# Last cross-attention of a Perceiver pair of layers: maxima over two pieces at a time, and the second half of the queries moved

## The diff under test

Two neighbouring pieces, in neighbouring banks, have their maxima taken by one instruction with two results. Both pieces are read 401 wide (`MAXED`; two of the pieces begin one key earlier, which changes no maximum). In stages 1 to 3 the first piece of a pair waits for all maxima before it; slots hold 4, 4, 4, 2, 2 pieces instead of 4, 3, 3, 3, 3. The second half of the queries is multiplied after the 16 pieces of stage 0 instead of after the fourth, and ScalarE copies it after the row of maxima of stage 0; the order in which the queries are finished changes too.

```diff
-        QUERIES = [(0, 0), (1, 0), (1, 1), (0, 1)]
+        QUERIES = [(half, b) for half in range(2) for b in range(B)]
+        MAXED = [(0, 401), (400, 801), (800, 1201), (1200, J)]
-        SLOT_M = [[4, 3, 3, 3, 3, 0, 0]] * 3 + [[0] * 7]
+        SLOT_M = [[4, 4, 4, 2, 2, 0, 0]] * 3 + [[0] * 7]
...
-                js = slice(*PIECES[i])
+                js = slice(*MAXED[i])
...
                 if g >= (2 if s else 4):
-                    pe.wait_ge(S["E_max"], g - (1 if s else 3))
+                    pe.wait_ge(S["E_max"], g - (n % 2 if s else 3))
...
                 scores_piece(0, n)
-                if n == 3:
-                    queries(1)
+            queries(1)
             maxima_rows(0)
...
-            for half, b in QUERIES:
+            def queries_high(half, b):
                 act.wait_ge(S["E_q_psum"], half + 1)
-                if (half, b) == QUERIES[-1]:
+                if (half, b) == (0, 1):
                     act.wait_ge(S["E_q"], 1)
...
-                if (half, b) == QUERIES[0]:
-                    for n in range(IN_NORM, IN_QUERIES):
-                        act_value(act, n)
...
+            queries_high(0, 0)
+            for n in range(IN_NORM, IN_QUERIES):
+                act_value(act, n)
+            queries_high(0, 1)
             for n in range(IN_QUERIES, len(VALUE_STEPS)):
                 act_value(act, n)
             maxima_rows_out(0)
+            queries_high(1, 0)
+            queries_high(1, 1)
...
-                dve.wait_ge(S["E_qhi"], (1, 3, 3, 4)[QUERIES.index((half, b))])
+                dve.wait_ge(S["E_qhi"], (1, 2, 4, 4)[QUERIES.index((half, b))])
...
-            def max_piece(s, n):
-                g = s * NM + n
-                js = PIECES[n % len(PIECES)]
-                dve.wait_ge(S["E_s_psum"], g + 1)
-                v.tensor_reduce(emx[s % 2][:, n // len(PIECES), n % len(PIECES):n % len(PIECES) + 1],
-                                PS[:, piece_bank(s, n), 0:js[1] - js[0]], AXX, ALU.max, negate=True).then_inc(S["E_max"], 1)
+            def max_pair(s, n):
+                g, w = s * NM + n, MAXED[0][1]
+                dve.wait_ge(S["E_s_psum"], g + 2)
+                v.tensor_reduce(emx[s % 2][:, n // len(PIECES), n % len(PIECES):n % len(PIECES) + 2],
+                                PS[:, piece_bank(s, n):piece_bank(s, n) + 2, 0:w], AXX, ALU.max, negate=True
+                                ).then_inc(S["E_max"], 2)
...
-            for n in range(NM):
-                max_piece(0, n)
+            for n in range(0, NM, 2):
+                max_pair(0, n)
...
-                    for piece in pieces:
-                        max_piece(*piece)
+                    for piece in pieces[::2]:
+                        max_pair(*piece)
```

## What the kernel has to compute

```python
def _L1_xattn_ref(x, context, context_mask, Wq, Wk, Wv, Wo):
    hd = DIM // HEADS                     # 256 // 16
    scale = hd ** (-0.5)
    q = (x @ Wq).reshape(B, N, HEADS, hd).transpose(0, 2, 1, 3)
    k = (context @ Wk).reshape(B, M, HEADS, hd).transpose(0, 2, 1, 3)
    v = (context @ Wv).reshape(B, M, HEADS, hd).transpose(0, 2, 1, 3)
    scores = jnp.einsum('bhid,bhjd->bhij', q, k) * scale
    scores = jnp.where(context_mask[:, None, None, :], scores, max_neg)
    attn = jax.nn.softmax(scores, axis=-1)
    out = jnp.einsum('bhij,bhjd->bhid', attn, v)
    return out.transpose(0, 2, 1, 3).reshape(B, N, DIM) @ Wo
x = x + _L1_xattn_ref(_layernorm(x, axis=-1), ctx_768, mask_BxS2_bf1, L1_xattn_Wq, ...)
```

## Where the time went without the edit

| | |
|---|---|
| time, median of 3 (lowest, highest) | 310.78 us (309.92, 312.89) |
| profiled execution's own time | 309.92 us |
| its span (slowest core; all cores) | 308.1 us (298.2 to 308.1) |
| PE, VectorE, ScalarE busy | 267.4 (87%), 176.1 (57%), 127.0 us (41%) |
| maxima, all 64 | 33.8 us busy, 570 ns each |
| matmuls of the pieces, all 128 | 22.2 us busy, 375 ns each |
| TensorE's mean granted clock, slowest core | 0.917 |

### Profiler output for the unedited kernel

How to read it: one execution, slowest core, us unless ns; L and a number is a source line. 1 busy time by engine, 2 the same in 40 slices (tenths; PEclk the granted TensorE clock), 3 DMA queues, 4 the chain that set the end, 5 groups by cost and what they waited for, 6 DMA issues and landing times.

```text
span 308.1 us, 6555 instructions; the slowest of 8 cores (298.2 to 308.1 us)
## 1 busy us (share of the span) xinstructions
PE 267.4 (87%) x2779; PEld 191.2 (62%) x2779; DVE 176.1 (57%) x368; ACT 127.0 (41%) x245; POOL 77.7 (25%) x125
## 2 busy tenths in 40 slices
PE   7899399989796899898989989598999979968793
PEld 7555145556684646686769875366667739826582
DVE  3999998599982014044527438987885130393203
ACT  4146424768562103544522043255656603267030
POOL 2869994299653000010000130100000000000000
PEclk9999756999999758999999999689999998979977
DMA  6962257000225995699220088200000033000000
GB/s 143 266 207 64 51 151 219 2 1 0 53 65 195 364 203 81 138 217 391 123 102 1 2 354 286 34 2 5 4 3 4 4 113 162 0 2 0 0 2 18
DMA packets 11769, 31.07 MB, mean 101 GB/s; under 512 B 3637, under 2 KB 7737, under 8 KB 10715
## 3 DMA queue, kind: packets, MB, share of 16 engines
q1 hardware_dynamic: 11444, 30.37, 34.1%
q10 hardware_dynamic: 296, 0.28, 0.3%
HBM read 25.38 MB, written 0.13 MB: 83 GB/s over the span
## 4 chain that ended last, share of the span: by engine, by line
PE 56%; DVE 21%; DMA 8%; issue 6%; ACT 6%; POOL 1%; POOLq 0%; SPq 0%; DVEq 0%; ACTq 0%
DMA z_region<-in_ctx 7%; PE PS L1421 5%; PE PS L1471 4%; PE PS L412 4%; PE PS L1950 4%; PE PS L413 4%; PE PS L1951 4%; DVE keys_region L1623 3%; PE PS L1449 3%; PE PS L459 3%; DVE z_region L858 2%; ACT z_region L347 2%; PE PS L460 2%; ACT keys_region L347 2%; PE PS L579 2%
## 5 line engine op out<-in xcount | busy, mean ns | idle before, releaser
L379 POOL TENSOR_TENSOR bn<-bn,mhalf 128x1 f32<-128x1 f32 x10 | 6.2, 620 | 168.8 <-DVE bn L361 168.8
L347 ACT ACTIVATE z_region<-PS 128x256 f32<-128x256 f32 (+11 forms) x42 | 24.2, 620 | 50.6 <-PE PS L383 17.7
L1623 DVE TENSOR_REDUCE keys_region<-PS 128x1 f32<-128x401 f32 (+1 forms) x64 | 33.8, 570 | 7.7 <-PE PS L1421 7.4
L1579 ACT ACTIVATE keys_region<-PS 124x1024 f32<-124x1024 f32 (+1 forms) x28 | 26.5, 963 | 19.4 <-PE PS L1449 19.2
L347 ACT ACTIVATE keys_region<-PS 128x400 bf16<-128x400 f32 (+8 forms) x48 | 21.6, 483 | 29.1 <-PE PS L413 18.2
L855 DVE MAX8 z_region<-z_region 128x8 f32<-128x1601 f32 x15 | 27.4, 1826 | 5.0 <-PE PS L562 4.7
L858 DVE MATCH_REPLACE8 z_region<-z_region 128x1601 f32<-128x1601 f32 x16 | 29.0, 1810 | 0.0
L347 ACT ACTIVATE values_region<-PS 124x256 f32<-124x256 f32 (+2 forms) x28 | 11.9, 429 | 29.9 <-PE PS L460 25.6
L1421 PE MATMUL PS<-z_region,keys_region 97*64 97x400 bf16 (+1 forms) x128 | 22.2, 375 | 1.6 <-DVE keys_region L1623 0.9
L1449 PE MATMUL PS<-keys_region,z_region 100*64 100x128 bf16 (+2 forms) x416 | 20.7, 231 | 1.3 <-ACT keys_region L347 1.2
L1449 PEld LDWEIGHTS PS<-keys_region,z_region 100*64 100x64 bf16 (+2 forms) x416 | 16.6, 116 | 5.2 <-ACT keys_region L347 1.9
(11 more groups left out here) (326 smaller groups left out, 515.2 us busy)
## 6 DMA issues: line engine op xcount, KB each, us to landing
z_region<-keys_region SPq DMA_DIRECT2D x24, 200.1 KB, 5.6
w_region<-in_wD SPq DMA_DIRECT2D x1, 4008.0 KB, 13.9
w_region<-in_wF SPq DMA_DIRECT2D x1, 3072.0 KB, 11.1
z_region<-in_ctx SPq DMA_DIRECT2D x2, 1116.0 KB
w_region<-in_wB SPq DMA_DIRECT2D x1, 2048.0 KB, 14.5
values_region<-in_wG SPq DMA_DIRECT2D x1, 2048.0 KB, 7.5
w_region<-in_wB SPq DMA_DIRECT2D x1, 1792.0 KB
z_region<-in_wC SPq DMA_DIRECT2D x1, 1412.0 KB, 12.8
```

The lines of the kernel that those rows point to most:

```text
L347: return nc.scalar.activation(o, i, ACT.Copy, scale=scale)
L1579: nc.scalar.activation(eP[g % RING][0:r, 0:n, :], PS[0:r, 2 * (g % 2):2 * (g % 2) + n, :], ACT.Exp).then_inc(S["E_p"], 1)
L1623: v.tensor_reduce(emx[s % 2][:, n // len(PIECES), n % len(PIECES):n % len(PIECES) + 1], PS[:, piece_bank(s, n), 0:js[1] - js[0]], AXX, ALU ...
```

## Forecast, written ahead of the run

The prediction took TensorE and VectorE to be tied by two banks in stages 1 to 3. It added 11 us of serial chain, 2 of late queries and 1 of clock, 14 us in all, to reach 325 us, range 318 to 331.

## On the chip

Slower: a run takes 8.6% more time than it did.

The changed kernel takes 337.05 us (median of 12 runs, 332.88 to 342.16); the kernel before takes 310.82 us (14 runs). The ratio is 1.086, 95% interval 1.080 to 1.092: slower by 26 us, where 14 were forecast. In some executions, of either kernel, the cores of one half of the chip show a lower granted clock and the time is some per cent longer; the ratios leave these out, the medians do not.

What follows compares the result with a forecast made beforehand.

Steps and rivals of the forecast that it cites:

- The serial chain: Stages 1 to 3: piece, piece and shared maximum run in series, 1.8 or 1.6 us per pair; 11 us in all.
- TensorE's clock: More idle TensorE may cost another 1 to 2 us through a lower clock; 1 us in the sum.
- Queries behind the pieces: Stage 1's first piece waits for its half of the queries, copied later: 1.8 us later, 2 in the sum.
- Stage 0: In stage 0, with four banks, pairs save about 1 us, which values between pieces mostly take back.
- The gain that was meant: VectorE's maxima: merging two removes one fixed cost per pair, about 1.0 us against 1.1.

## Afterwards

### Why the prediction had the right cause and half of the loss

The kernel became slower by 26.2 us (310.82 to 337.05). The main cause is that a pair of pieces in the later stages holds both of the banks they have: TensorE can't begin the next pair until the shared maximum ends, and VectorE can't begin the maximum until the second piece is there, so that the waits form one serial chain. With single maxima, their slots and their wait put back in the later stages alone the kernel took 311.09 us. This chain makes about 14 us of the loss at full clock (4.8 and 5.2 us seen in two of three stages, the third an estimate), and most of the rest is the lower clock that TensorE was granted meanwhile. The prediction named the cause, gave the chain 11 us and the clock 1.

The steps, one by one. A stretch is the time from one stage's row of maxima (the matmuls that turn its maxima into rows) to the next stage's; the first, second and third stretch hold the pieces of stages 1, 2 and 3.

- **The serial chain: right, but sized too small.** It was forecast at 1.8 us for a pair with turned scores between its pieces and 1.6 for one without, 3.7 us more for each of three stages. At full clock the pairs took 1.92 and 1.69 us, and the two stretches that could be seen wholly at full clock were 4.8 and 5.2 us longer than before (17.53 against 12.76, 18.10 against 12.90). Of the 1.1 and 1.5 us over the forecast the pairs themselves make about 0.9 (five by 0.12 and three by 0.09); the rest stays open. Two parts add up in the second stretch: making the first piece of a pair wait for all maxima, with single maxima kept, gave 15.37 us at full clock, 2.6 more than before (0.4 of it from the fuller slots); sharing the instruction added 2.2, because the maximum then waits for the second piece too.
- **TensorE's clock: the step that failed.** "More idle TensorE may cost another 1 to 2 us through a lower clock" was a remark with no row behind it, and stood in the sum with 1 us. With matmuls added into the waits, the chain unchanged at 1.69 us for a pair, the clock stayed at 1.00 in the second and third stretches, and these were 3.2 and 2.3 us shorter (17.53 against 20.72, 18.10 against 20.41), on all eight cores alike; the whole kernel took 328.88 us, 8.2 less. With the tighter wait alone and no matmul added, the third stretch took 15.36 us on the one core that kept the full clock and 18.5 to 19.7 on the seven where it fell to 0.68 to 0.73. So the clock cost 5.5 us in two of the three later stages, where 1 to 2 were allowed for the whole kernel, and it cost more in the first stretch and in stage 0 (below). In the changed kernel's third stretch 7.44 us ran at a granted 0.96 while TensorE was busy 4.18 us of it, with waits of 0.58 to 0.93 us; in the next 8.75 us the granted clock was 0.50, 1.2 of 2.4 GHz. No wait of a piece for a maximum was over 1.2 us. And the lower clock feeds the chain, since the pieces are links of it: a pair then takes 2.47 us with turned scores and 2.04 without. The Trainium skill, "TensorE: Matmul & The Clock Gate", section "A second HAM failure mode: psum-queue depth-cycling", describes a kernel that cycles through PSUM banks and idles briefly so often that its clock swings between the two levels. The trace agrees: 7.44 us at 0.96 were followed by 8.75 at 0.50, and the three stretches of the change had 0.54, 0.67 and 0.75 granted.
- **Queries behind the pieces.** Forecast: the first piece of the next stage 1.8 us later. It came 3.81 us behind the row of maxima (197.36 to 201.17) against 1.54 before (194.94 to 196.48), 2.3 later. With the queries put back the first stretch was 2.0 us shorter (21.76 against 23.76), but in the whole time, 335.45 us, the difference is inside the interval. The step was right in its size, near enough, and small in its weight.
- **Stage 0: wrong in its parts.** Forecast: the pairs save about 1 us, and values between the pieces take most of it back. By themselves the pairs cost 0.7 us there: with the queries put back among the pieces, the time from the first piece to the row of maxima was 11.3 us at 0.99 or 1.00 on all eight cores, against 10.6 to 10.7 before. Moving the queries away took 0.9 off again where the clock held: 10.4 us on three cores of the changed kernel. But on five cores, the slowest among them, the clock fell here too, to 0.67 on average, and the same work took 13.2 to 13.3 us. In the three profiled kernels with the late queries the clock fell in stage 0 on five, four and three of eight cores; in the four without, the kernel before among them, on none. What decides between the cores stays open.
- **The gain that was meant.** The shared maximum is cheaper, as forecast: 992 ns against two of 570, 31.3 us instead of 33.8 for all. It lay on an engine that had time: VectorE waited 0.28 of the 1.89 us of a slot before.

Between the two slowest cores the spans differ by 27.2 us. The row of maxima of stage 0 comes 2.4 us later, with the clock at 0.67 there on the slowest core. The second stretch is 8.0 us longer, 4.8 by the chain and 3.2 by the clock; the third 7.5, 5.2 and 2.3. The first is 9.5 longer: 2.0 by the queries, and the rest is not parted by a run. An estimate: where the clock was held at 0.92 on one core by the added matmuls, this stretch took 20.53 us against 23.76, so the clock is about 3.2 of it and the chain about 4.3. That makes 14 us of chain where 11 were forecast, about 11 of clock where 1 was, and 2 of queries, as forecast. The sum of 14 us missed mostly by its clock, and by 3 us in its chain.

```profile
243.22:250.66 7.44, 4.18 (x104) 2.75 (x104) 3.97 (x4) 2.05 (x2) 0.00 (x0) 0.96 0.01 2
250.66:259.41 8.75, 7.49 (x120) 4.81 (x121) 2.98 (x3) 2.44 (x4) 0.00 (x0) 0.50 0.01 3
```

These are the two parts of the changed kernel's third stretch, in the view of windows (its length, busy time and instructions of PE and the other engines, granted clock): first a TensorE that is half idle, then what followed. 104 matmuls were 4.18 us of busy time, the next 120 were 7.49. So the busy share of the second, 86%, comes mostly from the lower clock: 15% more matmuls took 79% more busy time.

### What to carry to other kernels

An instruction that serves two buffers at once makes them one: count how many are left before counting the instructions saved, and draw the cycle (last producer, consumer, first producer) with its waits. That two such groups fit is not enough by itself: in stage 0, with four banks, the pairs alone still cost 0.7 us. Where a change makes TensorE wait often, price all its matmuls in that stage at the lower clock as one case of the forecast, with rows at that clock, even if each wait is short.

### What the runs showed of the hardware that was not expected

Adding work made the kernel faster: with 168 matmuls of 128x128 added in waits of TensorE the time was 328.88 us instead of 337.05, and the granted clock was 1.00 on all eight cores in two stretches where it had averaged 0.67 and 0.75. In the changed kernel it had fallen there although no single wait of a piece for a maximum was longer than 1.2 us.

The same stage of the same kernel ran at different clocks on different cores of one execution: in stage 0 of the changed kernel three cores took 10.4 us at 1.00 and five took 13.2 to 13.3 at 0.67.
